# A two-layer graph kernel: six banks for the first extra products, the output taken before the subtraction, and a reordered last unit

## What was changed

Three parts of layer 1 change together. (1) Up to step 10 the extra products go round over six banks, the two of before and the four accumulators; two q products move from step 2 to steps 1 and 2. (2) In a step that takes a unit's output, VectorE does so before the subtraction of the maximum. (3) The last unit: subtractions of older pairs are drawn into the last score steps (`FIRST_IN`, `LAST_IN`), the last pair's scores are taken by halves, the first two pairs of the last unit are subtracted, exponentiated and split by halves, its attention product goes into the banks of the scores and the extra products, the very last attention product runs tile by tile and each tile is taken when it is done; rows are normalized in five parts, the first three with a power on GpSimd and the scaling on ScalarE, the fourth's scaling on ScalarE too.

```diff
+    FIRST_IN = {PAIRS - 3: PAIRS - 12, PAIRS - 2: PAIRS - 11, PAIRS - 1: PAIRS - 9}
+    LAST_IN = {PAIRS - 4: PAIRS - 13, PAIRS - 2: PAIRS - 10}
+    SPLIT = 2
+    def subtracted_first(step):
+        return FIRST_IN.get(step, step - BEHIND)
-    Q_AT = {2: ((1, 0), (1, 1)), 13: ((2, 0),), ...
+    Q_AT = {1: ((1, 0),), 2: ((1, 1),), 13: ((2, 0),), ...
+    TURNS = 2 + TPB
+    first_steps = len(FIRST) + sum(len(extras(step)) for step in range(LAG - 1))
+    x_place = [n % TURNS if n < first_steps else n % 2 for n in range(len(at))]
...
+        x_banks = [extra[0][:], extra[1][:]] + [acc[:, t, :] for t in range(TPB)]
+        def output(u, t):
+            if u < UNITS - 1:
+                return acc[:, t, :]
+            return score[:, t, :] if t < RC else extra[t - RC][:]
...
 TensorE
-                o = extra[n % 2]
-                if n >= 2:
-                    pe.wait_ge(x_free, n - 1)
+                o = x_bank[n]
+                if x_before[n] is not None:
+                    pe.wait_ge(x_free, x_before[n] + 1)
...
+                if p < PAIRS - 1:
+                    for rc in range(RC):
+                        for t in range(TPB):
+                            last = product(p, c, rc, t)
+                    last.then_inc(attended, 1)
+                else:
+                    for t in range(TPB):
+                        for rc in range(RC):
+                            last = product(p, c, rc, t)
+                        last.then_inc(tile_done, 1)
...
 ScalarE
+            def normalize(tiles, part):
+                act.wait_ge(scaled, part + 1)
+                for t in tiles:
+                    nc.scalar.activation(y[:, t, :], y[:, t, :], ACT.Identity, bias=rstd[:, 3, t:t + 1], scale=rstd[:, 2, t:t + 1]).then_inc(normed, 1)
...
+            for p in range(LAST, LAST + SPLIT):
+                for rc in range(RC):
+                    exponentials_of(p, rc)
+                    attention_hi_of(p, rc)
...
 VectorE, each step
-                if 0 <= step - BEHIND < PAIRS - TAIL:
-                    subtract_max(step - BEHIND)
...
                 if j == LAG - C and u >= 2:
                     take_output(u - 2)
-                early = extras(step)[:1] if step < LAG else []
+                if step >= BEHIND:
+                    subtract_max(subtracted_first(step))
+                early = extras(step)[:1] if step == LAG - 1 else []
...
+                    last_fold()
+                    attention_lo(step - BEHIND)
+                    for rc in range(RC):
+                        last_scores(rc)
...
+                if step in LAST_IN:
+                    subtract_max(LAST_IN[step])
...
 VectorE, after the last scores
+            block_max(UNITS - 1)
+            gather_quads(UNITS - 1)
+            attention_lo(LAST - 2)
+            combine_quads(UNITS - 1)
+            copy_quads(UNITS - 1)
+            spread_max(UNITS - 1)
+            attention_lo(LAST - 1)
+            subtract_max_of(LAST, 0)
...
+            tile_sum(0)
+            tile_output(0)
+            tile_sum(1)
+            tile_stats(0)
...
-            normalize(EARLY, 1)
-            take_output(UNITS - 1)
-            dve.wait_ge(acc_free, UNITS)
-            row_stats(LATE)
-            row_moments(LATE)
-            normalize(LATE, 2)
+            row_moments(EARLY + 1)
+            row_scales(EARLY + 1)
+            for t in PARTS[EARLY + 1]:
+                nc.vector.tensor_scalar(y[:, t, :], y[:, t, :], mv[:, t, 0:1], rstd[:, 2, t:t + 1], ALU.subtract,
+                                        ALU.mult).then_inc(normed_dve, 1)
```

More of the change, by code:

```diff
@@ L682, in layer1, with mark @@
     STEPS = PAIRS + LAG
-    TAIL = C
+    LAST = PAIRS - C
+    FIRST_IN = {PAIRS - 3: PAIRS - 12, PAIRS - 2: PAIRS - 11, PAIRS - 1: PAIRS - 9}
[3 more added lines that the diff above has]
+        return FIRST_IN.get(step, step - BEHIND)
+    def mark(p, part=RC - 1):
+        if p < LAST:
+            return p + 1
+        return LAST + (p - LAST) * RC + part + 1 if p < LAST + SPLIT else p + 1 + SPLIT
     VW = D + 2
@@ L726, in layer1 @@
     NW = len(chunks)
+    TURNS = 2 + TPB
+    first_steps = len(FIRST) + sum(len(extras(step)) for step in range(LAG - 1))
+    x_place = [n % TURNS if n < first_steps else n % 2 for n in range(len(at))]
+    x_before = [max((m for m in range(max(0, n - TURNS), n) if x_place[m] == x_place[n]), default=None) for n in range(len(at))]
+    in_acc = max(n for n in range(first_steps) if x_place[n] >= 2)
     AHEAD = 2
@@ L812, in w_lo_wait @@
                 eng.wait_ge(w_lo_pool, sum(1 for i in range(w + 1) if i not in by_dve))
-        EARLY, LATE = list(range((NB - 1) * TPB)), list(range((NB - 1) * TPB, NT))
+        PARTS = [list(range(i * TPB, (i + 1) * TPB)) for i in range(NB - 1)] + [list(range(NT - TPB, NT - 2)), list(range(NT - 2, NT))]
+        EARLY = NB - 1
         block = ctx.enter_context(nc.Block())
@@ L877, in load_w, with scale @@
                 pool.dma_start(w_raw[w % 2][:], src_of[kind][:, :, c * D:(c + 1) * D]).then_inc(w_in[w % 2], 16)
+            def scale(part):
+                cols = slice(PARTS[part][0], PARTS[part][-1] + 1)
+                pool.wait_ge(var_done, part + 1)
+                pool.wait_ge(w_lo_pool, lows)
+                pool.wait_ge(capped_done, QUADS * (UNITS - 2 if part == 0 else UNITS))
+                nc.gpsimd.tensor_tensor(rstd[:, 2, cols], rstd[:, 0, cols], neg_half[:, cols], ALU.pow).then_inc(std_done, 1)
+                pool.wait_ge(std_done, part + 1)
+                nc.gpsimd.tensor_tensor(rstd[:, 3, cols], rstd[:, 1, cols], rstd[:, 2, cols], ALU.mult).then_inc(scaled, 1)
+                pool.wait_ge(scaled, part + 1)
             def cap(u):
@@ L928, in _ @@
                     pool.dma_start(wo_raw[:], g["wout"][(h + 1) * D:(h + 2) * D, :].rearrange("(k p) n -> p k n", p=P)).then_inc(wo_in, 16)
+            for part in range(1, EARLY):
+                scale(part)
             pool.wait_ge(xh_in, 16 * (HEADS - 1))
@@ L981, in scores, with product @@
                         last = three(score[:, rc, :], kt_hi[:, k, keys], kt_lo[:, k, keys], q_hi[:, k, :], q_lo[:, k, :], k == 0, k == KT - 1)
-                last.then_inc(scored, 1)
+                    if p == PAIRS - 1 or rc == RC - 1:
+                        last.then_inc(scored, 1)
+            def product(p, c, rc, t):
+                rows, o = slice(t * P, (t + 1) * P), output(p // C, t)
+                first, end = c == 0 and rc == 0, c == C - 1 and rc == RC - 1
+                v_hi, v_lo = vp_hi[:, c * RC + rc, :], vp_lo[:, c * RC + rc, :]
+                nc.tensor.matmul(o[:, 0:VW], pt_hi[p % 2][:, rc, rows], v_hi, start=first, stop=False)
+                nc.tensor.matmul(o[:, 0:D], pt_hi[p % 2][:, rc, rows], v_lo, start=False, stop=False)
+                return nc.tensor.matmul(o[:, 0:VW], pt_lo[p % 2][:, rc, rows], v_hi, start=False, stop=end)
@@ L984, in attend @@
             def attend(p):
                 u, c = divmod(p, C)
-                pe.wait_ge(pt_split, p + 1)
-                pe.wait_ge(x_free, at["vp", u // NB, c] + 1)
-                if c == 0 and u > 0:
+                pe.wait_ge(pt_split, mark(p))
+                pe.wait_ge(x_free, max(at["vp", u // NB, c], in_acc) + 1)
+                if c == 0 and 0 < u < UNITS - 1:
                     pe.wait_ge(acc_free, u)
-                for rc in range(RC):
-                    first, end = c == 0 and rc == 0, c == C - 1 and rc == RC - 1
-                    v_hi, v_lo = vp_hi[:, c * RC + rc, :], vp_lo[:, c * RC + rc, :]
-                    for t in range(TPB):
[L994 to L997, removed]
@@ L1033, in extra_hi @@
                     return
-                o = halves(extra[n % 2], R)
+                o = x_bank[n].rearrange("p (a b) -> p a b", b=R)
                 act.wait_ge(x_full, n + 1)
@@ L1086, in _ @@
                     w_hi_half(n + 2)
-            for step in range(STEPS):
+            for step in range(PAIRS):
                 h, s = divmod(step, HS)
-                if 0 <= step - BEHIND < PAIRS:
+                if step >= BEHIND and subtracted_first(step) == step - BEHIND:
                     exponentials(step - BEHIND)
+                if step >= BEHIND:
                     attention_hi(step - BEHIND)
+                if subtracted_first(step) > step - BEHIND:
+                    exponentials(subtracted_first(step))
+                if step in LAST_IN:
+                    exponentials(LAST_IN[step])
                 if s == XH_AT and h + 1 < HEADS:
@@ L1100, in _ @@
                 u, j = divmod(step, C)
[L1101 to L1106, removed]
+                if j == 2 and u > 0:
+                    masked_exponentials(u - 1)
+                if step == PAIRS - 5:
+                    normalize(PARTS[0], 0)
+            attention_hi(LAST - 2)
+            attention_hi(LAST - 1)
+            for p in range(LAST, LAST + SPLIT):
+                for rc in range(RC):
```

(98 more changed lines are left out.)

87 lines of the change are left out of this document (67 added, 20 removed).

## What the kernel has to compute

```python
q = (x @ Wq).reshape(h, n, d)
k = (x @ Wk).reshape(h, n, d)
v = (x @ Wv).reshape(h, n, d)
a = jnp.einsum('hnd,hmd->hnm', q, k) * scale
a = a + spatial_encoding + edge_encoding          # both are adj
mask = spatial_encoding == 0.0
a = jnp.where(mask, -1000000.0, a)
a = jax.nn.softmax(a, axis=-1)
a = jnp.where(mask, 0.0, a)
out = jnp.einsum('hnm,hmd->hnd', a, v)
...
x = _layernorm(x + out @ Wout)
```

## Baseline

| what | value |
|---|---|
| median of three runs | 2178.37 us (2175.43 to 2179.64) |
| the profiled execution | 2179.65 us, span 2177.6 us, granted clock 0.989 |
| PE busy | 2101.2 us (96%) |
| PEld busy | 1948.7 us (89%) |
| DVE busy | 1911.9 us (88%) |
| ACT busy | 1010.3 us (46%) |
| POOL busy | 706.2 us (32%) |
| chain of waits | PE 75%, DVE 6%, issue 2% of the span |

### Profiler output for the unedited kernel

One profiled execution on the slowest core, in us unless ns is written; L12 is line 12 of the kernel. 1 busy time (PEld: TensorE's weight loads), 2 busy tenths in 40 slices (PEclk: granted clock), 3 DMA queues, 4 the chain that ended last, 5 costly groups with the idle time before them and its releaser, 6 DMA issues.

```text
span 2177.6 us, 37710 instructions
## 1 busy us (share of the span) xinstructions
PE 2101.2 (96%) x14608; PEld 1948.7 (89%) x14608; DVE 1911.9 (88%) x2517; ACT 1010.3 (46%) x1412; POOL 706.2 (32%) x660
## 2 busy tenths in 40 slices
PE   7999968998999999999999999999999999999996
PEld 6999957888999999999999999999999999999986
DVE  6999968999889898988889888988898889888888
ACT  5788742333444444344443544444444443444334
POOL 0444447666321342124212422143213321332000
PEclk9999989999999999999999999999999999999998
DMA  3544146444322332334223333333223323332211
GB/s 107 197 155 165 66 174 210 154 155 160 117 91 96 109 127 88 102 98 130 93 93 107 117 107 97 97 119 110 93 98 121 112 92 102 112 112 89 83 67 39
DMA packets 93473, 248.32 MB, mean 114 GB/s; under 512 B 13664, under 2 KB 37472, under 8 KB 91136
## 3 DMA queue, kind: packets, MB, share of 16 engines
q1 hardware_dynamic: 71728, 176.74, 24.8%
q0 software_dynamic: 20528, 68.31, 9.6%
q10 hardware_dynamic: 1056, 1.05, 0.1%
HBM read 208.29 MB, written 37.77 MB: 113 GB/s over the span
## 4 chain that ended last, share of the span: by engine, by line
PE 75%; DVE 6%; issue 2%; ACT 0%; POOL 0%; DVEq 0%; ACTq 0%
PE l_acc L995 10%; PE l_acc L997 10%; PE l_acc L996 10%; PE l_score L935 10%; PE l_score L936 10%; PE l_score L937 10%; PE l_extra L935 5%; PE l_extra L937 5%; PE l_extra L936 5%; DVE l_pt_lo L1111 1%; DVE l_ring L1251 1%; DVE l_ring L1188 0%; DVE xt L1251 0%; DVE xt L1188 0%; DVE l_run L1201 0%
## 5 line engine op out<-in xcount | busy, mean ns | idle before, releaser
L995 PE MATMUL l_acc<-l_vp_hi,l_pt_hi 128*128 128x258 f32 x2048 | 583.6, 285 | 14.9 <-DVE x L1277 9.9
L997 PE MATMUL l_acc<-l_vp_hi,l_pt_lo 128*128 128x258 f32 x2048 | 579.3, 283 | 0.0
L996 PE MATMUL l_acc<-l_vp_lo,l_pt_hi 128*128 128x256 f32 x2048 | 576.6, 282 | 0.0
L864 POOL TENSOR_TENSOR l_w_lo<-w_raw,l_w_hi 128x512 fp32r<-128x512 f32 x182 | 291.4, 1601 | 813.2 <-ACT l_w_hi L1027 812.0
L1047 ACT ACTIVATE l_ring<-l_ring 128x1024 f32<-128x1024 f32 x164 | 174.0, 1061 | 538.5 <-DVE l_ring L1251 538.5
L935 PE MATMUL l_score<-l_qt_hi,l_kt_hi 128*128 128x512 f32 x1024 | 408.7, 399 | 6.6 <-DVE l_ring L1188 4.8
L995 PEld LDWEIGHTS l_acc<-l_vp_hi,l_pt_hi 128*128 128x128 f32 x2048 | 388.5, 190 | 20.9 <-issue 10.9
L937 PE MATMUL l_score<-l_qt_hi,l_kt_lo 128*128 128x512 f32 x1024 | 405.8, 396 | 0.0
L936 PE MATMUL l_score<-l_qt_lo,l_kt_hi 128*128 128x512 f32 x1024 | 405.8, 396 | 0.0
L996 PEld LDWEIGHTS l_acc<-l_vp_lo,l_pt_hi 128*128 128x128 f32 x2048 | 390.3, 191 | 3.3
L997 PEld LDWEIGHTS l_acc<-l_vp_hi,l_pt_lo 128*128 128x128 f32 x2048 | 388.7, 190 | 0.0
(11 more groups left out here) (181 smaller groups left out, 4200.2 us busy)
## 6 DMA issues: line engine op xcount, KB each, us to landing
l_bias_t<-bias_scratch SPq DMA_DIRECT2D x224, 512.0 KB, 3.2
l_adj_n<-in_adj_dram SPq DMA_DIRECT2D x8, 2048.0 KB, 8.1
at_scratch<-l_raw SPq DMA_DIRECT2D x64, 256.0 KB, 2.1
l_bias_t<-at_scratch SPq DMA_DIRECT2D x32, 512.0 KB, 3.9
bias_scratch<-l_bias_t POOLq DMA_DIRECT2D x32, 512.0 KB, 3.6
w_raw<-in_L_gnn_Wv_dram POOLq DMA_DIRECT2D x64, 256.0 KB, 3.3
w_raw<-in_L_gnn_Wq_dram POOLq DMA_DIRECT2D x62, 256.0 KB, 3.3
w_raw<-in_L_gnn_Wk_dram POOLq DMA_DIRECT2D x56, 256.0 KB, 3.3
```

Source lines behind the costliest of these rows:

```text
L864: nc.gpsimd.tensor_tensor(lo, w_raw_tile(w), hi.bitcast(f32), ALU.subtract).then_inc(w_lo_pool, 1)
L995: nc.tensor.matmul(acc[:, t, 0:VW], pt_hi[p % 2][:, rc, rows], v_hi, start=first, stop=False)
L996: nc.tensor.matmul(acc[:, t, 0:D], pt_hi[p % 2][:, rc, rows], v_lo, start=False, stop=False)
L997: last = nc.tensor.matmul(acc[:, t, 0:VW], pt_lo[p % 2][:, rc, rows], v_hi, start=False, stop=end)
```

## Timing with the edit

The edit saved 0.72% of the run time.

The changed kernel takes 2161.29 us (median of four runs, 2160.38 to 2163.4) against 2178.82 us before (median of four): ratio 0.9928, 95% interval 0.9915 to 0.9941, 17.5 us less. The profiled execution took 2161.47 us with a span of 2159.3 us, 18.3 us less than the span before.

The account below looks back on a forecast made before the run. The prediction took TensorE to set the pace through most of layer 1, but not at its two ends. Its terms summed as 5 + 2 + 6 + 3 + 4 - 1 = 19 us, from 2178.4 to 2159 us, range 2149 to 2169 us.

Parts of the forecast that it names:

- First steps: Start of layer 1: six banks instead of two take away TensorE's waits for VectorE, counted half, 5 us won.
- Output ahead of the subtraction: Accumulator hand-over between the ends of layer 1: taking the output ahead of the subtraction gives back 2 us.
- The end's idle time and clock: From 2120 to 2170 us: 6 of 10 us of TensorE's idle time and 3 of 4 us of clock come back.
- After the last product: VectorE's about 10 us alone at the end fall to 6 by tile by tile accumulators and normalization elsewhere: 4 us.
- The added subtractions in the last steps: Last steps, where VectorE has little room: the subtractions added there lose 1 us.
- The strongest way to slower: Output work delays exponential and split about 1 us in some 30 units: 30 us lost, 2189 us; slower: 0.05.

## Looking back

### Why the time fell by 17.5 us, and where the prediction's terms were off

The main cause is the new end: with the end alone the kernel was 8.5 us faster (ratio 0.9961), with the output taken ahead of the subtraction alone 6.3 us (0.9971), with the six banks alone 3.4 us (0.9983), and all three together gave 17.5 us. By the traces the end has 8.75 us and the order 4.2 us. The prediction had said 2159 us (2149 to 2169), and 2161.3 us were measured. Its total was good because errors cancelled: the end and the banks were taken too large, the output order too small. (Steps are the 256 pairs of layer 1, numbered from 0.)

- **First steps: 5 us forecast, 3.4 us measured.** The prediction took half of TensorE's 9.6 us of waits for banks as a gain. The part that was real is the one ahead of step 0: the 2.0 us wait for the low part of k vanished, and with the six banks alone step 0 came 3.5 us sooner after layer 1's first product (2.7 us in the full change). The 7.6 us of waits before the counts, which carried most of the term, gave little up to step 27: 1.3 us with the banks alone; in the changed kernel's trace 0.2 us were lost again. Three variants differ from the changed kernel in their last steps alone: two lost 0.2 us too, and the third gained 1.5 us. So that part differs between executions of the same code (the wait before one of the counts is 1.8 us where 0.2 us were lost, and 0.3 us where 1.3 and 1.5 us were gained). In the changed kernel 3.7 us of the 7.6 us stayed and 2.0 and 1.8 us of other waits for VectorE took the place of the rest; all waits from 290 to 430 us fell from 15.0 to 13.3 us. The bank was mostly where TensorE noticed that VectorE was late.

- **Output ahead of the subtraction: 2 us forecast, 6.3 us measured (interval 3.5 to 8.9 us).** This was the step that failed. It was sized by TensorE's waits for the accumulators, taken as a loss of every unit between the ends. They are not: the 9.9 us before the change are four waits, of 2.7 us at 446 us, 2.2 us at 504 us, 1.3 us at step 252 and 3.7 us before the last unit, and from 600 to 2080 us the trace shows no wait of TensorE at all. The trace with this order alone has 4.2 us ahead of the last scores: 1.1 us at step 252, where the wait for the accumulators fell from 1.3 to 0.2 us, as the prediction meant it; 0.7 us spread over 219 steps; 0.6 us up to step 27; and 1.8 us at step 27. There the wait for the accumulators fell from 2.2 to 1.1 us, but VectorE, busy for 9.90 of 10 us, set the step's length, by a kind of gain that the prediction did not have: two VectorE instructions took 2.68 and 2.53 us before and 1.93 and 1.22 us after, since they no longer met GpSimd's instructions in the same way; GpSimd's took 2.13 instead of 1.30 us. The Trainium skill, page "SBUF — State Buffer", section "SBUF: two separate sides", says that VectorE with two SBUF inputs and a GpSimd instruction that reads SBUF share one pair of ports as an exclusive lock for a whole instruction, not as a split of bandwidth, and that the one that starts first gets the pair. The trace agrees as to the exclusion (2.53 us is about 1.22 + 1.30). As to who wins it doesn't follow the starts in the profile: where VectorE's start is 0.13 us ahead of GpSimd's (507.28 and 507.41) VectorE is stretched, and where it is 0.24 us ahead (505.89 and 506.13) GpSimd is. The traced start of a VectorE instruction lies up to 0.1 us ahead of the end of the one before it, so that it need not be the moment at which the ports are taken. Of the other 2.1 us of the 6.3, 0.8 lie in the end of that trace, which is as much shorter with the six banks alone too (49.8 instead of 50.6 us), and the rest is in no trace: the profiled execution was the second slowest of six.

- **The end's idle time and clock: 6 + 3 us forecast, 7.7 us measured from the last scores to the last product.** Idle time gave 3.5 us (7.9 to 4.4 us), the clock 4.2 us (busy 42.7 to 38.6 us for the same 302 matmuls, granted clock 0.90 to 1.00). So the sum was near, but the shares were not. The prediction counted 10 us of idle time in the four stretches from 2120 to 2170 us, but 2.4 us of them lie behind the last product (it ended at 2167.6 us) and stood in its next term again. Of the clock's 4.2 us, about 1 us is chance: two other executions of the old end have 41.7 us of busy time. More than half of the idle time stayed, 2.7 us of it in one gap behind the last scores, where TensorE waits for the low part that VectorE makes between the pieces of the last maximum; the high part that it needs was ready 3.1 us before VectorE began it. The largest known piece is the last unit's own banks. With that unit put back into the accumulators the kernel took 2165.85 us, 4.6 us more, and this stretch was 3.8 us longer, 1.2 us idle and 2.6 us by the clock: in this trace a hand-over of 2.3 us cost more in clock than in waiting. Taking the last unit's first two pairs whole instead of by halves changed nothing that the times show (2162.57 us, with 0.5 us less of idle time). The remainder, 7.7 - 3.8 = 3.9 us, is left to what else acts there: the older pairs' subtractions ahead of the last scores, the last scores taken by halves, the statistics moved, and the clock's chance. None of them was tried alone, so which it is stays open.

- **After the last product: 4 us forecast, 2.7 us measured (10.0 to 7.3 us).** With twelve tiles scaled on VectorE again, and the output still taken tile by tile, the time behind the last product was 9.97 us, so that the tile by tile output gains nothing without the scaling moved away. The reverse was not tried. By the timeline of the kernel before, the scaling of twelve tiles held up the last output by 1.1 us only (the products ended at 2167.6, the output began at 2168.74), so an estimate from these rows is that moving the scaling alone gives about 1.1 us of the 2.7, and the rest needs both. What stays is the chain of the last two tiles (sum, reciprocal, output, statistics, square root, scaling, store).

- **The added subtractions in the last steps: 1 us lost forecast; nothing of the kind between steps 247 and 254.** The changed kernel gained 0.9 us there, and the new end alone lost 0.2 us: VectorE took them in without delaying the scores. At the last step they do show: its bias addition begins 8.0 us after the one before it, against 5.65 us in the kernel before, behind two subtractions (2.35 us) that stand there. From these subtractions (2109.96 us) to the low part of the 2.7 us gap (2119.18 us) VectorE is idle for 0.3 us only, so they stand in the line ahead of that gap; what the gap would be without them was not tried.

- **The strongest way to slower** was that every unit's exponential would come late by the output's 1.66 us. The units in the middle show no loss: steps 30 to 247 gained 0.6 us, and TensorE has no wait from 600 to 2080 us in the changed kernel's trace, as it had none before. The low part comes only after the bias addition and the running maximum (1.22 + 1.23 us), and the exponential and the high part (1.06 + 1.05 us) are done by then.

Part of the spans' difference of 18.3 us is chance. Layer 1 began 0.5 us sooner, though nothing ahead of it was changed; over the variants this start lies from 0.5 us later to 1.5 us sooner. And 1.6 us came at steps 29 to 30, where the granted clock from 520 to 530 us was 1.00 in the changed kernel. Of the three variants with the same code up to there, one had 1.00 too and two had 0.83, and did not gain them. Single traces can differ by so much without any change of the kernel, and the medians are the better measure of a part.

### What to carry to other kernels

When an engine that paces a kernel is drained at its end, give the last unit banks of its own and take every task off the engine that comes after the last product: the first saved 3.8 us in the traces (4.6 us by the medians), the second 2.7 us together with an output taken tile by tile. A wait for a buffer is only worth its time if the engine that empties the buffer isn't itself full; four more banks against 9.6 us of such waits were worth 3.4 us. Where VectorE and GpSimd are both busy, look at how the durations of the same instruction differ before sizing a reordering: moving 2 us of output work ahead of one subtraction took 2.1 us of stretch off VectorE in one step.

### What the runs showed of the hardware

- An instruction of VectorE with two SBUF operands of 128 x 1024 numbers takes 1.22 us alone and up to 2.53 or 2.68 us when it meets GpSimd's. Which of the two engines was stretched went with a tenth of a microsecond: VectorE in the two traces where its instruction starts 0.13 us ahead of GpSimd's, GpSimd in the two where it starts 0.24 and 0.25 us ahead.
- TensorE's clock fell to half behind a gap of 2.0 us in one execution and stayed up behind the same gap in another. Granted clock from 520 to 530 us, in the kernel with the last unit in the accumulators and then in the changed kernel, which have the same instructions up to there:

```profile
520.00:530.00 10.00, 8.03 (x49) 6.87 (x49) 7.62 (x9) 3.32 (x5) 7.42 (x7) 0.83 0.33 114
```

```profile
520.00:530.00 10.00, 8.05 (x63) 7.33 (x62) 9.13 (x10) 4.09 (x6) 8.04 (x8) 1.00 0.32 117
```

  The busy time is equal, and 49 matmuls stand against 63: this is the 1.6 us of steps 29 to 30. The levels are 1.2 and 2.4 GHz (products of 256 columns start 0.21 us apart at the one and 0.12 us at the other), and the Trainium skill, page "TensorE: Matmul & The Clock Gate", section "What's actually happening", has the same two.
- On GpSimd a power took 1.87 us for 128 x 4 numbers, where a product of the same shape took 0.23 us. The power is nearly as long as ScalarE needs to scale four tiles of 128 x 256 (2.08 us; VectorE scales eight in 2.67 us).
